# Eight-core block of experts, delta-rule attention and experts: order of the first norm's power, of the attention's preparation, and number of warm-up products

## The diff under test

In the first layernorm, GpSimd computes the power after the first pair of mask operations instead of after the fourth. In `prepare`, the token weights' products come after the key projections and their exponential ahead of the silus; the next-row betas come before the value convolution; the square sums come before the second values `v1`; VectorE instead of ScalarE copies the first turn's keys; GpSimd writes the scaled identity ahead of the near masks for the first turn, and behind them for the others. The warm-up counts at the start, ahead of the diagonal products and ahead of the last experts are smaller by 2, 2 and 5; the one ahead of the attention stays at 18.

```
--- before.py
+++ after.py
@@ -43,7 +43,7 @@
 
 
 
-WARM_START, WARM_TURNS, WARM_ROUTER, WARM_SHORT, WARM_KEYS = 10, 18, (1, 5), 4, 18
+WARM_START, WARM_TURNS, WARM_ROUTER, WARM_SHORT, WARM_KEYS = 8, (18, 13), (1, 5), 4, 16
 
 
 PASS_CHUNKS = (tuple(range(CHUNKS)), (OUT,))
@@ -68,7 +68,7 @@
 
 GATE_ITEM = [(0, "gt1"), (0, "nt1"), (NQ - 1, "pt1"), (NQ - 1, "gt1")]
 
-PREPARE = ["k0", "k1", "q0", "q1", "v0", "g0", "g1", "v1", "sk0", "sk1", "sq0", "dg0"]
+PREPARE = ["k0", "k1", "q0", "q1", "v0", "g0", "g1", "sk0", "sk1", "sq0", "v1", "dg0"]
 
 
 def schedule(turn):
@@ -572,16 +572,23 @@
                                                 base=m - 1 - from_end, pattern=[[2 * m, 64 // m], [0, m]],
                                                 channel_multiplier=-sign).then_inc(S["consts"], 1)
                         made += 1
-                    if l == 1:
-                        layernorm(0)
+                        if l == 0 and c == 0:
+                            layernorm(0)
                 nc.gpsimd.affine_select(out=anti[:, :], in_=anti[:, :], compare_op=ALU.not_equal, fill=1.0,
                                         base=1 - P, pattern=[[1, P]], channel_multiplier=1).then_inc(S["consts"], 1)
 
-            def set_w(q):
+            def set_identity(q):
 
                 if q >= 2:
 
                     pool.wait_ge(S["u1_full"], q - 1)
+                units = slice(NU * q, NU * (q + 1))
+                nc.gpsimd.tensor_tensor(
+                    vw[q % 2][:, 0], ident.unsqueeze(1).broadcast_to([P, NU, P]),
+                    beta[:, units].unsqueeze(2).broadcast_to([P, NU, P]), ALU.mult).then_inc(S["vw_set"], 1)
+
+            def set_near(q):
+
                 if q >= 1:
 
                     pool.wait_ge(S["paired"], 4 * q)
@@ -592,9 +599,6 @@
                         masks[:, 0, c, :].unsqueeze(1).unsqueeze(1).broadcast_to([P, 2, 2, 64]),
                         by_chunk(beta2[:, units])[:, c].unsqueeze(3).broadcast_to([P, 2, 2, 64]),
                         ALU.mult).then_inc(S["near_set"], 1)
-                nc.gpsimd.tensor_tensor(
-                    vw[q % 2][:, 0], ident.unsqueeze(1).broadcast_to([P, NU, P]),
-                    beta[:, units].unsqueeze(2).broadcast_to([P, NU, P]), ALU.mult).then_inc(S["vw_set"], 1)
 
             def level(q, l, g):
 
@@ -662,7 +666,8 @@
             layernorm(1)
             pool.wait_ge(S["beta_made"], 1)
             pool.wait_ge(S["beta2_made"], 1)
-            set_w(0)
+            set_identity(0)
+            set_near(0)
             for q in range(NQ):
                 for l in range(LEVELS):
                     scale_keys(q, l)
@@ -674,7 +679,8 @@
                         for g in range(2):
                             totals(l, g)
                     if l == 4 and q + 1 < NQ:
-                        set_w(q + 1)
+                        set_near(q + 1)
+                        set_identity(q + 1)
             routes(1, slice(0, 4))
             layernorm(2)
             routes(1, slice(4, F))
@@ -879,9 +885,10 @@
 
                 act.wait_ge(S["qk_made"], 2 * q + 1)
                 kk = kqs[0].rearrange("p (h c t) -> p c h t", h=QH, c=CHUNKS)
-                for c in range(CHUNKS):
-                    nc.scalar.copy(kr[q % 2][:, QH * c:QH * (c + 1), :], backward(kk[:, c]) if c else kk[:, c]
-                                   ).then_inc(S["kr_made"], 1)
+                if q:
+                    for c in range(CHUNKS):
+                        nc.scalar.copy(kr[q % 2][:, QH * c:QH * (c + 1), :], backward(kk[:, c]) if c else kk[:, c]
+                                       ).then_inc(S["kr_made"], 1)
 
 
                 if q:
@@ -950,7 +957,10 @@
                                          scale=nega[:, 1, h:h + 1]).then_inc(S["ge_made"], 1)
 
             def prepare():
-                for name in ("k0", "k1", "q0", "q1"):
+                for name in ("k0", "k1"):
+                    evacuate(-1, name)
+                token_weights()
+                for name in ("q0", "q1"):
                     evacuate(-1, name)
                 act.preload_act_table_set("silu_and_others")
                 evacuate(-1, "v0")
@@ -960,7 +970,6 @@
                 silu(0, 1, kqs[1])
                 square(0, 1)
                 act.preload_act_table_set("natural_log_exp_and_others")
-                token_weights()
                 for name in ("sk0", "sk1"):
                     evacuate(-1, name)
                 for step in range(3):
@@ -1430,6 +1439,14 @@
                 V.scalar_tensor_tensor(out=kqs[z], in0=kqs[z], scalar=float(P) ** -0.5 if z else 1.0,
                                        in1=flat2(acc[z]), op0=ALU.mult, op1=ALU.mult).then_inc(S["qk_made"], 1)
 
+            def first_keys():
+
+                dve.wait_ge(S["qk_made"], 1)
+                kk = kqs[0].rearrange("p (h c t) -> p c h t", h=QH, c=CHUNKS)
+                for c in range(CHUNKS):
+                    V.tensor_copy(kr[0][:, QH * c:QH * (c + 1), :], backward(kk[:, c]) if c else kk[:, c]
+                                  ).then_inc(S["kr_made"], 1)
+
             def first_level(q):
                 set_diagonal(q)
                 for g in range(2):
@@ -1442,11 +1459,12 @@
             def prepare():
                 for name in ("k0", "k1", "q0", "q1"):
                     conv(-1, name)
+                token_weights()
                 logits()
-                token_weights()
+                next_beta()
                 conv(-1, "v0")
-                next_beta()
                 norm(0, 0)
+                first_keys()
                 softplus(0)
                 norm(0, 1)
                 for g in range(2):
@@ -1680,7 +1698,7 @@
 
             warm(WARM_START, 2)
             ffn(0)
-            warm(WARM_TURNS, BG[2])
+            warm(WARM_TURNS[0], BG[2])
             pe.wait_ge(S["out_acc"], passed(0))
             layernorm(1)
             def decayed(q, l, g):
@@ -1890,6 +1908,10 @@
                         last = MM(beta_bank[:, n * H:(n + 1) * H], xnT[:, kt, n * P:(n + 1) * P], wbs[:, kt, :],
                                   start=kt == 0, stop=kt == KT - 1)
                 last.then_inc(S["beta_full"], 1)
+
+            def low_rank_decays():
+
+                pe.wait_ge(S["beta_exp"], 1)
                 for kt in range(KT):
                     last = MM(pb[PR][:, 0:T], wf1s[:, kt, :], xnT[:, kt, :], start=kt == 0, stop=kt == KT - 1)
                 last.then_inc(S["xf_full"], 1)
@@ -1904,13 +1926,18 @@
                 last.then_inc(S["beta_next"], 1)
 
             def prepare():
-                for name in ("k0", "k1", "q0", "q1", "v0"):
+                for name in ("k0", "k1"):
                     item(-1, name)
                 token_weights()
+                for name in ("q0", "q1", "v0"):
+                    item(-1, name)
+                low_rank_decays()
                 pe.wait_ge(S["xf_ev"], 1)
-                for name in ("g0", "g1", "v1", "sk0", "sk1", "sq0"):
+                for name in ("g0", "g1"):
                     item(-1, name)
                 next_beta()
+                for name in ("sk0", "sk1", "sq0", "v1"):
+                    item(-1, name)
                 warm(WARM_KEYS, DG[1])
                 item(-1, "dg0")
                 for g in range(2):
@@ -1965,7 +1992,7 @@
             squares(1)
             for h in range(1, QH):
                 projected(h)
-            warm(WARM_TURNS, DG[0])
+            warm(WARM_TURNS[1], DG[0])
             pe.wait_ge(S["wo_acc"], NQ - 1 + QH)
             ffn(1)
```

## The computation

```
x = x + 0.5 * ffn(layernorm(x))      # 8 groups of low-rank experts, routing by top 6 of 64, and a shared expert
x = x + attention(layernorm(x))      # gated delta rule, 16 heads of 128
x = x + 0.5 * ffn(layernorm(x))

layernorm(x) = (x - mean) / sqrt(var + 1e-5)

# attention, for every head
q, k, v = silu(conv4(x @ Wq)), silu(conv4(x @ Wk)), silu(conv4(x @ Wv))
q, k = q * rsqrt(sum(q*q) + 1e-6), k * rsqrt(sum(k*k) + 1e-6)
beta = sigmoid(x @ Wb)
g    = exp(-exp(A_log) * softplus(x @ Wf1 @ Wf2 + dt_bias))
S    = S * g_t;  S = S + k_t (x) (v_t - k_t.S) * b_t;  o_t = q_t.S * 128**-0.5      # step by step in time
out  = (rmsnorm(o) * silu(x @ Wg + bg)) @ Wo
```

## Where the time went without the edit

| | |
|---|---|
| median of 3 runs | 378.65 us |
| the profiled execution, its own time | 378.46 us |
| its span on the slowest core | 376.6 us |
| spans of the 8 cores | 373.5 to 376.6 us |
| granted clock of the cores, mean | 0.982 to 0.991 |
| TensorE busy | 340.8 us, 91% |
| VectorE busy | 251.9 us, 67% |
| ScalarE busy | 182.3 us, 48% |
| GpSimd busy | 157.3 us, 42% |

### Profiler output for the unedited kernel

The page is one execution under the profiler, slowest core; times in us unless marked ns, Lnnn a source line. Parts: engine busy times, 40 slices in busy tenths (PEclk is TensorE's granted clock), DMA queues, the critical chain, the costliest instruction groups (busy, mean ns, idle before and its releaser), DMA issues.

```text
span 376.6 us, 6369 instructions; the slowest of 8 cores (373.5 to 376.6 us)
## 1 busy us (share of the span) xinstructions
PE 340.8 (91%) x2139; PEld 300.8 (80%) x2139; DVE 251.9 (67%) x683; ACT 182.3 (48%) x379; POOL 157.3 (42%) x291
## 2 busy tenths in 40 slices
PE   5988999999997888979999899899888899979996
PEld 4767888888877778769887589787678888969995
DVE  2465445444599999967999667997767553454643
ACT  1242222111488568675588647595742847233110
POOL 8602112000006976619757339585199544002100
PEclk9689999999999999999999989999999999999999
DMA  7999997000025101512003210000012399000000
GB/s 175 225 325 325 289 326 196 39 2 0 3 46 150 30 0 58 146 31 77 2 1 78 92 57 0 1 2 3 3 54 56 100 289 279 13 3 0 2 2 14
DMA packets 13679, 32.87 MB, mean 87 GB/s; under 512 B 3408, under 2 KB 7248, under 8 KB 12112
## 3 DMA queue, kind: packets, MB, share of 16 engines
q1 hardware_dynamic: 13648, 32.47, 30.4%
HBM read 32.34 MB, written 0.13 MB: 86 GB/s over the span
## 4 chain that ended last, share of the span: by engine, by line
PE 66%; ACT 12%; DVE 12%; issue 5%; POOL 4%; POOLq 0%; ACTq 0%; DVEq 0%
PE pb L1616 8%; PE pb L1847 7%; PE pb L1705 7%; PE pb L1733 5%; PE pb L1618 4%; PE pb L1720 3%; PE pb L1642 3%; PE pb L1641 3%; PE pb L1603 2%; ACT arena L772 2%; DVE arena L1335 2%; DVE arena L1402 2%; PE pb L1852 2%; PE pb L1799 2%; PE pb L1860 2%
## 5 line engine op out<-in xcount | busy, mean ns | idle before, releaser
L640 POOL TENSOR_TENSOR arena<-arena 128x256 f32<-128x256 f32 x56 | 40.1, 737 | 51.2 <-ACT arena L900 28.5
L1402 DVE SCALAR_TENSOR_TENSOR arena<-pb,arena 128x255 f32<-128x255 f32 (+2 forms) x144 | 50.7, 423 | 7.5 <-ACT arena L839 7.5
L1705 PE MATMUL pb<-arena 128*128 128x192 f32 x224 | 46.7, 333 | 2.2 <-POOL arena L619 2.2
L616 POOL TENSOR_TENSOR arena<-arena 128x256 f32<-128x256 f32 x56 | 39.1, 698 | 18.3 <-PE pb L1705 18.3
L1733 PE MATMUL pb<-arena 128*128 128x128 f32 x192 | 33.3, 290 | 8.9 <-ACT arena L772 8.6
L1616 PE MATMUL pb<-arena 128*128 128x256 f32 (+1 forms) x192 | 39.5, 328 | 1.2 <-DVE arena L1119 1.2
L1733 PEld LDWEIGHTS pb<-arena 128*128 128x128 f32 x192 | 27.8, 193 | 14.2 <-ACT arena L772 11.7
L1705 PEld LDWEIGHTS pb<-arena 128*128 128x128 f32 x224 | 35.7, 190 | 4.0 <-POOL arena L619 3.5
L1847 PE MATMUL pb<-xnT,arena 128*128 128x256 f32 (+1 forms) x192 | 38.3, 345 | 0.6 <-ACT xnT L699 0.6
L1847 PEld LDWEIGHTS pb<-xnT,arena 128*128 128x128 f32 x192 | 31.6, 190 | 3.6 <-ACT xnT L699 0.9
L1720 PEld LDWEIGHTS pb<-arena 128*128 128x128 f32 x192 | 25.2, 191 | 11.5 <-issue 6.0
(11 more groups left out here) (220 smaller groups left out, 737.8 us busy)
## 6 DMA issues: line engine op xcount, KB each, us to landing
arena<-expert_w SPq DMA_DIRECT2D x12, 1088.0 KB, 17.8
arena<-head_w SPq DMA_DIRECT2D x4, 1536.0 KB, 9.5
arena<-expert_scale SPq DMA_DIRECT2D x12, 320.0 KB, 13.9
arena<-gate_w SPq DMA_DIRECT2D x4, 514.0 KB, 4.3
arena<-out_w SPq DMA_DIRECT2D x4, 512.5 KB, 4.7
arena<-route_w SPq DMA_DIRECT2D x12, 144.0 KB, 13.6
arena<-head_w SPq DMA_DIRECT2D x4, 256.0 KB, 3.4
shw<-shared_gu SPq DMA_DIRECT2D x1, 704.0 KB, 5.5
```

The costliest lines, as they stand in the source:

```text
L616: nc.gpsimd.tensor_tensor(k2[:, :, 0:2 * nb], k2[:, :, 0:2 * nb], first.unsqueeze(3).broadcast_to([P, 2, 2 * nb, m]), ALU.mult).then_inc(S ...
L640: nc.gpsimd.tensor_tensor(r2, r2, by.unsqueeze(3).broadcast_to([P, QH, nb, m]), ALU.mult).then_inc(S["kr_scaled"], 1)
L1402: V.scalar_tensor_tensor(out=whole, in0=shifted_in, scalar=small[:, hp, h, 4 * z + i:4 * z + i + 1], in1=whole, op0=ALU.mult, op1=ALU.add) ...
L1705: last = MM(bank[:, hh].rearrange("p z (n m) -> p z n m", m=m), krp[l % 2][:, h, :], later, start=True, stop=True)
```

## A guess before measuring

TensorE was taken to bound most of the kernel, but not the three changed places. Terms 2.2 + 0.3 + 1.2 + 0.9 = 4.6 us off, 4.3 kept, gave 374.3 us, between 372.3 and 376.3.

## Measured

Run time went down by 0.94%.

| | before | changed |
|---|---|---|
| median of the slowest core, same chip, first comparison | 378.42 us | 374.86 us |
| ratio, 95% interval | | 0.9906 (0.9891 to 0.992) |
| the profiled execution, its own time | 378.46 us | 374.84 us |
| its span on the slowest core | 376.6 us | 372.9 us |
| spans of the 8 cores | 373.5 to 376.6 us | 370.4 to 372.9 us |

The account below looks back on a forecast made before the run.

Parts of the forecast that it names:

- The power of the first norm: Start: power begins at about 4.8 us instead of 7.12, two fewer warm-ups free TensorE for the transposes; 2.2 us off.
- 0.3 more by the clock: Second slice of the page: less idle time ahead might shorten the low-clock stretch, worth up to 2 us, counted at about 0.3.
- nothing there waits for a transfer: Start: weight loads leave slack; behind the first statistics nothing in the first 30 us waits for a transfer.
- The preparation: Attention preparation: VectorE takes ScalarE's two key copies (1.12 us) from between decays and packing; 1.2 us off.
- set only 0.3 us aside: Preparation: some gain may be lost to VectorE's added copies, so 4.3 us is kept of the 4.6 sum.
- the collision of the query norm: Preparation: VectorE's query norm took 2.29 us, ending just behind GpSimd's identity multiply, which now comes earlier; no separate size.
- A chain that shifts as a whole: Behind each of the three changed places, what follows was said to shift as a whole; no separate size.
- The last warm-ups: End: 18 warm-ups run to 330.18, rows are ready at 329.11; thirteen end near 329.0, 0.9 us off.
- The later request for the next heads' weights: Preparation: next heads' weights are asked for about 4 us later and keep some 2 us of slack.
- The way to slower: Beside the experts, two shortened warm-ups: half clock 6 us longer after each, costing 3 us each; 380.3 us; slower 0.03.

## Afterwards

### Why the prediction held, and which of its terms did not

The total was forecast as 374.3 us and came out as 374.86, and 375.35 when measured again. It came out by other parts than were forecast. **The main cause of the gain is the preparation of the attention together with the full clock that TensorE keeps behind it:** with the new preparation alone the mean core ran 2.1 us shorter (372.91 against 375.05 us), and the power alone gave 0.0 (375.04).

- **The power of the first norm, forecast at 2.2 us for the start, and 0.3 more by the clock: the step that failed.** The local reading was nearly right: the power starts at 5.2 us instead of 7.1 in the mean core (4.8 was forecast), and the transposes at 6.73 instead of 8.35. The forecast then let the whole chain behind it shift. Instead the lead was down to 0.5 us at the first expert's product (21.47 against 21.99) and gone at the first key product (94.81 against 94.57). Ahead of the first expert's product 1.1 us of it went, in large part to other engines and to transfers; what the clock took there was not told apart. The clearest cores are those at full clock from 8 to 20 us, four with the late power and eight with the early one. Leaving out the three of them that waited for the first weights, the product started at 20.40 to 20.57 us with the late power and at 20.29 to 20.70 with the early one: no lead was left, and on all eight with the early power VectorE had collided with GpSimd as shown next. Behind the first expert's product the clock took another 0.8 us, where the forecast had counted on 0.3 us from it: a half-clock stretch fell into the dense products of the first expert on 24 of 32 cores instead of 9, at 1.6 us each. With only the power and the two first warm-ups changed the kernel took 379.38 us against 378.31; with everything but these two changed it took 375.56, against 375.35 with them.

The collision. GpSimd now stands idle until the variance is there (1.33 us on core 4), so its masks end later (on that core at 15.18 instead of 13.91 us) and its route work moves from a gap of VectorE onto VectorE's critical rows. The changed kernel, core 5:

```profile
15.04 1.94 POOL L662 TENSOR_TENSOR rws<-arena,rws 32x384 fp32r<-32x384 f32 x2
...
15.15 1.86 DVE L1145 TENSOR_SCALAR arena<-arena 128x8 f32<-128x8 f32 x2
...
18.01 0.76 PE L1586 MATMUL pb<-ident_wide,arena 128*96 128x128 f32 x4 [1.62 <-DVE arena L1153]
```

and the same instructions of the kernel before, core 6:

```profile
13.80 1.94 POOL L658 TENSOR_TENSOR rws<-arena,rws 32x384 fp32r<-32x384 f32 x2
...
16.55 0.37 DVE L1136 TENSOR_SCALAR arena<-arena 128x8 f32<-128x8 f32 x2
...
17.91 0.76 PE L1568 MATMUL pb<-ident_wide,arena 128*96 128x128 f32 x4
```

Two instructions on 8 numbers a row took 1.86 us instead of 0.37, ending as GpSimd's ended, and TensorE waited 1.62 us. Its next transposes, the last row of each view, start at 18.01 us and at 17.91: the lead is used up. In the four traces with the early power these two instructions took over 0.8 us on 15 of 32 cores (over 1.8 us on 8 of them), in the four with the late power on none of 32. The Trainium skill, SBUF — State Buffer, "Who interferes with whom", says that GpSimd and certain VectorE instructions take a shared pair of ports as an exclusive lock, and that order of issue decides who blocks. By that rule, the trace agrees: VectorE was held until 17.01 and GpSimd's two ended at 16.98.

The first weights. The prediction held that nothing there waits for a transfer, as was so on every core of the kernel before. On core 7 of the changed kernel, VectorE waited 0.99 us for the first expert's weights:

```profile
19.15 0.56 DVE L1127 TENSOR_TENSOR arena<-arena 128x384 f32<-128x384 f32 x1 [0.99 <-DMA arena<-expert_w]
```

Such waits of more than 0.5 us stand on 6 of 32 cores with the early power and on 1 of 32 with the late one (2.30 us), so the earlier start is not their only cause.

- **The preparation, forecast at 1.2 us: right mechanism, mis-sized term.** The forecast took ScalarE's key copies off the chain (1.12 us). In the full-clock cores the stage is 0.53 us shorter (71.88 against 72.41). The rest of the 1.12 is lost as the forecast had feared, and it had set only 0.3 us aside for it: VectorE's copies stand ahead of the row that the decays need, ScalarE waits 0.93 us for it, and the decays start 0.7 us later after the first key product (20.98 us) than with the copies on ScalarE (20.31). With the copies put back on ScalarE the kernel took 376.91 us, the stage was 72.44 us long on its full-clock cores, as before the change (72.41), and its first level came 26.06 us after the first key product, against 26.03 before the change and 25.3 after it. That also refutes the collision of the query norm (2.29 us before, 0.68 after) as a gain of its own. What was not forecast for this part is the clock: TensorE stood idle for 2.57 us ahead of the diagonal products and now for 0.64 us, and the half-clock stretch behind it went from 11 of 24 cores to none of 32. Near 216 us it went from 13 of 24 cores to 1 of 32, in a stretch whose instructions and whose idle time (1.36 us in every core, before and after) did not change; that is 0.86 us of the mean core. "A chain that shifts as a whole" is the wrong picture of it: 52.00 us became 51.14 with no instruction touched.

- **The last warm-ups, forecast at 0.9 us: right.** The transposes start 0.75 us sooner after the statistics; the 13 warm-ups alone gave 377.41 us against 378.31, and 1.2 us in the mean core. The surplus is the clock again: with 18 warm-ups 9 of 24 cores met half clock in the last experts, with 13 it was 1 of 40. (Of the 18-warm-up kernels, the one with the new preparation met it on 2 of 8 cores and the two with the old one on 7 of 16, so the preparation may share in it.)

- **The later request for the next heads' weights** (113.57 instead of 109.89 us) cost nothing, as forecast: the next turn's key products start at 125.21 us with no wait for them.

- **The way to slower**, that less warming lets the clock fall, is half borne out: at the start the low stretches did move into the experts, and TensorE stayed at the lower level until after 12 us on 14 of 32 cores instead of 9, though whether it was the two missing warm-ups or the changed time of everything behind was not tried apart; at the end less warming went with fewer of them.

Why the low stretches near 216 us and near 335 us became rare can be read in part from all traces together. The same program meets them on some cores and not on others (near 216 us on 4 of 8 with only the last warm-ups changed), so they depend on where the core's work lies in time. The changes of the clock on a core all fall on one regular grid of times. Placed on that grid, the 1.36 us idle time ahead of 216 us began inside one band 0.9 us wide on all 16 core traces that then ran at half clock, and outside it on the 47 others. The idle time of 1.3 us in the last experts likewise: inside a band 0.9 us wide on all 10 that fell, outside on the 53 others. So the change left these two idle times as they were and moved the moment at which they come: by 1.0 us in the mean core from the first key product to the second turn, and by 0.75 us at the last norm. The Trainium skill, TensorE: Matmul & The Clock Gate, "What's actually happening", says that the activity monitor behind the clock runs freely and does not restart with a kernel; by that rule, the trace agrees that one idle time of 1.36 us is followed by half clock on one core and by full clock on its neighbour. That nearly all cores came to lie on the good side is luck of this program's timing as far as these runs show: nobody aimed at it, and whether another shift would undo it was not tried. It is also luck that the total came out, as about 1.9 us by the clock behind the preparation and the last norm, which the forecast did not have, stood in for the 2.5 us at the start, which gave nothing. Open stays as well why the parts do not add up in the slowest core.

### What to carry to other kernels

An instruction that starts earlier is a gain only as far as the next meeting point: follow the lead through the next two or three of them, and ask of each what it waits for second, and which other engine's work is now put beside it. On a kernel near TensorE's limit, count the stretches at half clock on every core and in several traces before and after a change, and go by the products' durations where the clock record has not begun; here fewer of them carried about half of a 3.5 us gain (0.5 us at 118, 0.9 at 217, 0.5 in the last experts, each the change in their share times their cost), and more of them in the first experts took 0.8 us of a 1.6 us lead. Such a gain hangs on when the idle times come, so it is to be measured again after every later change. When parts are measured alone, compare the mean over the cores beside the slowest one, as only the mean added up here (3.3 against 3.5 us).

### What the runs showed of the hardware

An idle time of TensorE as short as 1.36 us, in work that is otherwise dense, was followed by a stretch at 1.2 GHz on 13 of 24 cores, each costing 1.7 us, more than the idle time itself, and whether it was depended on the moment at which the idle time began. More warm-up products did not help: with 18 of them ahead of the last norm 9 of 24 cores fell to half clock in the experts behind, with 13 only 1 of 40; the idle time of 1.3 us ahead of those stretches stayed as it was, and only its moment moved. And two VectorE instructions on 8 numbers a row were held until GpSimd's two long ones had ended, 1.86 us in place of 0.37, and the same pair was stretched on 15 of 32 cores with the early power and on none of 32 with the late one.
